# A two-block transformer kernel: other weights for the list scheduler that orders its steps

### What is the reference?

```python
x = L0_attn_x                                  # (2, 1024, 128) f32
xn = _layernorm(x)
x = x + _L0_attn_ref(xn, ...) + _L0_ffn_ref(xn, ...)
xn = _layernorm(x)
x = x + _L1_attn_ref(xn, ...) + _L1_ffn_ref(xn, ...)

# _L0_attn_ref: 4 layers, 16 heads of 8, causal, relative positions
for l in range(4):
    xn = _ln(h, ln1_w[l], ln1_b[l])
    h = h + _attn(xn, ...)                     # softmax((q k + rel_shift((q + u) r)) * 8 ** -0.5) v, then Wo
    fn = _ln(h, ln2_w[l], ln2_b[l])
    h = h + gelu(fn @ W1[l].T + b1[l]) @ W2[l].T + b2[l]
# _L0_ffn_ref: xn @ (W + low-rank product).T + b
# _L1_attn_ref: 16 heads of 64, causal softmax attention
# _L1_ffn_ref: 8 experts of 176, top 2, and a shared expert of 352
```

### What was edited?

Only the numbers of the scheduler change: `TICK`, `FIRST`, and some entries of the two tables. No step, engine, time of the model, dependence or buffer size is changed. Entries that differ: `URGENCY` of T 3.07 to 2.81, M 2.26 to 2.54, M2 1.92 to 1.07, S 0.74 to 1.49, EX 2.58 to 2.51, TP 2.57 to 2.42, UP 1.54 to 2.24, ROUTE 2.71 to 2.68, WT 2.15 to 1.97; `HEAD_START` of F2 0.21 to 0.17, N1 0.37 to 0.38, M 0.28 to 0.29, S -0.41 to -0.36, XA 0.42 to 0.08, WT -0.07 to -0.06, Y -0.29 to -0.85.

```diff
-TICK = 0.02
-URGENCY = {"A": 1.42, "B": 1.89, "PV": 3.32, "T": 3.07, "E": 0.46, "M": 2.26, "M2": 1.92, "S": 0.74, "EX": 2.58,
-           "TP": 2.57, "CV": 1.6, "XA": 1.05, "XT": 2.7, "UP": 1.54, "DN": 0.52, "ROUTE": 2.71, "WT": 2.15,
-           "Y": 0.29}
-FIRST = 1.0
+TICK = 0.032
+URGENCY = {'A': 1.42, 'B': 1.89, 'PV': 3.32, 'T': 2.81, 'E': 0.46, 'M': 2.54, 'M2': 1.07, 'S': 1.49, 'EX': 2.51, 'TP': 2.42, 'CV': 1.6, 'XA': 1.05, 'XT': 2.7, 'UP': 2.24, 'DN': 0.52, 'ROUTE': 2.68, 'WT': 1.97, 'Y': 0.29}
+FIRST = 0.96
...
-HEAD_START = {"T": 0.12, "X": 0.45, "O": 0.07, "N2": 0.55, "L2": 0.42, "F1": 0.6, "F2": 0.21, "N1": 0.37,
-              "L1": 0.07, "KV": 0.09, "M": 0.28, "E": 1.01, "S": -0.41, "EX": 0.3, "CV": -0.2, "XA": 0.42,
-              "XT": -0.33, "UP": 0.03, "DN": -0.19, "ROUTE": -0.75, "WT": -0.07, "Y": -0.29}
+HEAD_START = {'T': 0.12, 'X': 0.45, 'O': 0.07, 'N2': 0.55, 'L2': 0.42, 'F1': 0.6, 'F2': 0.17, 'N1': 0.38, 'L1': 0.07, 'KV': 0.09, 'M': 0.29, 'E': 1.01, 'S': -0.36, 'EX': 0.3, 'CV': -0.2, 'XA': 0.08, 'XT': -0.33, 'UP': 0.03, 'DN': -0.19, 'ROUTE': -0.75, 'WT': -0.06, 'Y': -0.85}
```

### What does the profiler show before the change?

One profiled execution on the slowest core, in us unless ns is written; L12 is line 12 of the kernel. 1 busy time (PEld: TensorE's weight loads), 2 busy tenths in 40 slices (PEclk: granted clock), 3 DMA queues, 4 the chain that ended last, 5 costly groups with the idle time before them and its releaser, 6 DMA issues.

```text
span 932.2 us, 19062 instructions; the slowest of 8 cores (924.6 to 932.2 us)
## 1 busy us (share of the span) xinstructions
PE 824.1 (88%) x7464; PEld 529.5 (57%) x7464; DVE 606.5 (65%) x1492; ACT 500.5 (54%) x729; POOL 119.7 (13%) x166
## 2 busy tenths in 40 slices
PE   2678899899998998999997999998799999889998
PEld 2445455346565665566664556665455557455576
DVE  5567668785467777786775887767687523466432
ACT  2125366216766675656664666565466664466622
POOL 4211013001102211110130211012000000000000
PEclk8679799859999999999998999999899999899999
DMA  8655212400301341212134040220300111000020
GB/s 191 140 92 111 60 49 56 98 1 3 72 7 47 78 78 32 47 42 38 47 70 85 2 77 28 53 92 27 53 1 2 42 40 57 0 2 1 3 78 18
DMA packets 34584, 47.08 MB, mean 51 GB/s; under 512 B 5914, under 2 KB 28592, under 8 KB 31536
## 3 DMA queue, kind: packets, MB, share of 16 engines
q1 hardware_dynamic: 34496, 45.87, 22.5%
HBM read 36.02 MB, written 9.57 MB: 49 GB/s over the span
## 4 chain that ended last, share of the span: by engine, by line
PE 67%; DVE 17%; ACT 6%; DMA 5%; issue 4%; SPq 1%; POOL 0%; DVEq 0%; ACTq 0%; POOLq 0%
PE ctxb L1032 12%; PE scores L1010 11%; PE bank L979 10%; DVE mxa L1331 4%; PE scores L1061 4%; PE bank L1070 3%; DMA qst<-nm 3%; DVE mxb L1331 3%; PE bank L988 2%; PE bank L951 2%; PE scores L1016 2%; PE scores L1174 2%; ACT prob L825 2%; PE bank L1198 2%; PE bank L1183 2%
## 5 line engine op out<-in xcount | busy, mean ns | idle before, releaser
L825 ACT ACTIVATE prob<-scores 128x1024 f32<-128x1024 f32 x320 | 287.6, 937 | 196.2 <-PE scores L1010 118.8
L1331 DVE TENSOR_REDUCE mxa<-bank 128x1 f32<-128x512 f32 (+3 forms) x352 | 208.9, 634 | 75.6 <-PE bank L988 74.3
L979 PE MATMUL bank<-kst,qst 96*128 96x512 bf16 (+1 forms) x640 | 202.9, 361 | 19.2 <-DVE nm L1349 8.0
L1010 PE MATMUL scores<-qst,kst 98*128 98x256 bf16 (+1 forms) x1280 | 192.4, 268 | 16.2 <-DMA qst<-nm 11.8
L1331 DVE TENSOR_REDUCE mxb<-bank 128x1 f32<-128x512 f32 x256 | 164.8, 682 | 40.8 <-PE bank L979 40.0
L1032 PE MATMUL ctxb<-prob,vst 128*9 128x256 f32 (+1 forms) x2560 | 155.6, 362 | 0.6
L1010 PEld LDWEIGHTS scores<-qst,kst 98*128 98x128 bf16 x1280 | 121.3, 100 | 58.1 <-DMA qst<-nm 13.3
L979 PEld LDWEIGHTS bank<-kst,qst 96*128 96x128 bf16 x640 | 62.8, 101 | 83.4 <-DVE mxb L1331 18.9
L988 PE MATMUL bank<-identb,bmask 128*128 128x128 bf16 x512 | 105.5, 233 | 0.0
L1032 PEld LDWEIGHTS ctxb<-prob,vst 128*9 128x9 f32 x2560 | 54.8, 90 | 73.5 <-issue 29.5
L1016 PE MATMUL scores<-bmask,identb 128*128 128x256 bf16 x256 | 67.1, 277 | 0.0
(11 more groups left out here) (188 smaller groups left out, 1068.3 us busy)
## 6 DMA issues: line engine op xcount, KB each, us to landing
scr<-parts SPq DMA_DIRECT2D x16, 576.0 KB, 4.0
qst<-scr SPq DMA_DIRECT2D x16, 384.0 KB
kst<-scr SPq DMA_DIRECT2D x96, 64.0 KB
qst<-scr SPq DMA_DIRECT2D x32, 128.0 KB
wall<-in_moe SPq DMA_DIRECT2D x14, 256.0 KB, 2.8
wall<-in_wall SPq DMA_DIRECT2D x4, 576.0 KB, 5.6
qst<-scr SPq DMA_DIRECT2D x32, 64.0 KB
qst<-nm SPq DMA_DIRECT2D x128, 2.0 KB
```

Source lines behind the costliest of these rows:

```text
L825: act.activation(prob[:, e % PBUF, :, 0:w], scores[n % 2][:, :, 0:w], ACT.Exp, scale=SCALE0).then_inc(s("scores_free"), 1)
L979: mm = pe.matmul(out[:, 0:whole].rearrange("p (j t) -> p j t", t=CW), queries, kst[0:KDOT, l % 2, k0 // CW:(k0 + whole) // CW, head, :], s ...
L1010: mm = pe.matmul(scores[n % 2][:, r, 0:w], kst[0:KMAX, l % 2, st // TPC, g * GH + r, st % TPC * P:(st % TPC + 1) * P], qst[0:KMAX, c, g * ...
L1331: ins = dve.tensor_reduce(out, bank_of(step)[:, 0:n * w].rearrange("p (h t) -> p h t", h=n), AX_X, ALU.max)
```

### How long did it take before?

| what | value |
|---|---|
| time, median of 3 runs | 935.76 us (933.31 to 936.01) |
| the profiled execution, its own time | 933.96 us |
| its span, slowest core | 932.2 us (cores: 924.6 to 932.2) |
| PE busy | 824.1 us (88%) |
| DVE busy | 606.5 us (65%) |
| ACT busy | 500.5 us (54%) |
| POOL busy | 119.7 us (13%) |
| mean granted TensorE clock, this core | 0.947 |

### Did it help?

Change in run time: -3.7%.

The new weights make the kernel faster: 900.16 us (median of 4 runs, 895.49 to 902.16) against 934.53 us (932.56 to 936.01), a ratio of 0.963 with a 95% interval of 0.958 to 0.967. That is 34.4 us less, with the same number of instructions on each of the engines of the table.

What follows compares the result with a forecast made beforehand. The prediction took PE to bound the kernel. From 935.8 us it took 3 us net for shorter waits for maximum rows and 2 us for more full clock, about 931 us, with a range of 919 to 942.

Steps and rivals of the forecast that it cites:

- The change acts through the urgency of `M2`, the step that writes the maximum rows: On DVE where chunks of two layers meet: M2 at 1.07 passes A and B, maximum rows leave earlier, about 3 us net.
- Most of the loss lies where chunks of two layers meet and PE waits for the maximum rows: At layer joins row maxima come late: B waits 11.8 us in four places, A 8.0 us in fourteen.
- the net 3 us forecast: At layer joins: a third of 19.8 us of waits goes, half returns as A work on DVE pushed back.
- the four long waits: B on PE waits 11.8 us in four places for the DMA that puts row maxima into qst.
- 3 + 2 us: Whole kernel: 3 us net from shorter waits for maximum rows, plus 2 us more of full clock.
- the price of a mishap: A gap at another join makes PE run busy at half clock, as at 190 to 200 us: 5 us per 10 us.
- With shorter gaps 2 us more of full clock: On PE: shorter gaps were counted as 2 us more of full clock.
- Its 3.4 us of lost clock in each of two 10 us stretches: Two layer-join stretches, PE idle 3.5 and 3.9 us, clock 0.66: about 3.4 us each lost beside the idle time.
- PE bounds the kernel; an order wins only what PE idles and loses at half clock: Whole kernel: PE mostly over 90% busy at full clock; an order regains only its idle time and later half-clock loss.
- The second block gives no more than 1 us either way: Second block, where S gives way, XA loses its head start, Y is put off: at most 1 us, counted as nothing.
- Another join may fall into half clock and cost 5 us: Banks handed out in another order open a gap at another join: 5 us per 10 us; 941 us without gain.

### Why was the prediction wrong?

The prediction was 931 us, in a range of 919 to 942; the kernel takes 900.16 us. That it is faster was right, but not by the step that was to bring it, so the direction was luck; the size and the place were wrong.

**The main cause.** Before, at the end of layer 0, the short step that combines a unit's row maxima (`M`) stood in the list behind as many as 54 score steps (`A`) of later units (a unit is one layer, chunk of queries and group of heads; each layer has 16); after, behind 15 at most. In layer 3 it was 18 before and 6 after. Without `M` the unit's exponentials and all that follows them can't start. So in the first place DVE reduced maxima for some 25 us with no gap to speak of, ACT waited once for 23.9 us, and PE only fed DVE, most of that time at half clock. Then PE, at full clock, had to do what it couldn't start before (510 matmuls in 47.6 us, busy for 44.64), with DVE more than half idle. The new order puts the two side by side: the stretch from unit 11's first exponential to unit 16's takes 75.8 us instead of 93.0. Only 2.2 of these 17.2 us were PE without an instruction; the rest stood in the profile as busy PE. With the new order at both places (up to unit 16, and in layer 3) and the old one everywhere else the kernel took 902.76 us, which is 31.9 of the 34.4 us; with the first place alone 917.81 us, with the second alone 920.54 us, against 933 to 935 before.

**"The change acts through the urgency of `M2`, the step that writes the maximum rows": this step failed.** With that number alone changed the kernel took 935.05 us against 934.46, and the list differs in no more than one exchange of two neighbouring steps. The prediction took the urgency with the largest change and did not ask which step it lets pass which. `M`, whose urgency was even made worse, was the step that mattered: a head start of 0.29 instead of 0.28 for it alone, with nothing else changed, gave 915.28 us against 933.39.

**"Most of the loss lies where chunks of two layers meet and PE waits for the maximum rows": this step failed too.** Those waits fell from 19.8 to 16.7 us, and the gain was elsewhere. The 3.1 us are near the net 3 us forecast, but that is luck: a third of the waits (6.6 us) was to go and half of that to come back, all through a step that changed nothing. Nor do the places fit: the four long waits stand ahead of units 6, 11, 41 and 56, and none of these is at the start of a layer. The term that was mis-sized is the gain itself, 3 + 2 us where 34.4 were measured. The largest loss stood in the row that the prediction used only as the price of a mishap: from 190 to 200 us PE 10.00 us busy at a clock of 0.50, DVE 10.00 us busy, ACT 0.00. PE counts as busy there and has no wait to show, so a list of PE's waits can't find it. The row itself says that DVE works without a break and that ACT, which has 500 us of work in the kernel, does none of it there and has to do it later.

**"With shorter gaps 2 us more of full clock": mis-sized.** PE's busy time fell by 18.3 us with the same number of matmuls. That is not all time won by the clock, though: from 184 to 200 us DVE was busy 16.00 of 16 us, so PE at full clock would have waited for it. For the same reason half clock need not cost 5 us for each 10 us of a busy PE, as the prediction had it from this row. Its 3.4 us of lost clock in each of two 10 us stretches count idle time twice: with PE busy 6.49 and 6.08 us at a mean clock of 0.66, about 2.2 and 2.1 us can be lost. (These did not enter its sum.)

**"PE bounds the kernel; an order wins only what PE idles and loses at half clock": right as a frame**, since these two are the 32.6 us between the spans. But it hid that for a stretch DVE bounds the kernel, and that in the next PE works through what it couldn't start. The Trainium skill, "Perfetto Trace Analysis", section "Optimization Strategy", says of kernels whose most-contended engine changes over time: "performance may be improved by interleaving those regimes". The 93.0 us that became 75.8 agree. By the Trainium skill, the same page, "Perfetto Trace Analysis", section "Identifying the Most-Contended Engine", matmul busy time is not a good measure of how close a kernel is to roofline. The trace agrees, here by way of the clock: from 190 to 200 us the 96x512 matmul of the scores took 608 ns on average before, at half clock, and 382 ns in the same 10 us after, and PE reads 10.00 us busy with 43 matmuls and 9.07 us with 84.

**"The second block gives no more than 1 us either way": about right.** From its first score matmul to the end it takes 131.3 us before and 130.1 after, 1.2 us less, read on two different cores.

**"Another join may fall into half clock and cost 5 us": didn't come.** Before, PE idled for 3.5 us between 490 and 500 us; after, a gap of 4.9 us stands between 510 and 520 us. No new one cost as much as the two places won.

What stays open: how the gain in layer 3 divides between `M` and the other attention steps. Putting off its dense steps alone gave 3.4 of 13.9 us. With the head start of 0.29 for `M` alone the stretch from unit 53 to 58 shrank from 67.0 to 47.2 us, near the 44.5 of the new order, but the list that this number makes puts the dense steps off as well.

### What carries over to other kernels?

Look for stretches in which one engine is full and another, which has much work in the whole, has none; a busy PE at half clock beside them was a sign of it here, and not of work done. When an order is planned by a list with priorities, the step to protect is the short one that lets a second engine start (here `M`, 0.16 us on DVE), against the many equal steps that can run ahead, and its place in the list can be counted before anything runs. Small changes of weights move such an order as a whole, so undo them by splicing orders at fixed steps; a head start for one single step gave 28.5 us at its place and 7 at the end.

### What did the runs show of the hardware?

The granted clock fell to 0.50 at about 185 us, after PE had been busy 1.29, 1.85 and 0.95 us of three times 2 us at 1.00, and it stayed there until 202 us although from 186 us on the records have PE busy 2.00 of every 2 us. So a stretch can read as 100% busy at half clock for 16 us: the share of busy time and the granted clock have to be read together, with the count of matmuls beside them. Between 166.6 and 259.6 us only 1.00 and 0.50 stood for long, with values between them where it changed. The Trainium skill, "TensorE: Matmul & The Clock Gate", section "What's actually happening", names these two states, 2.4 and 1.2 GHz, and the trace agrees.
